# State space loop: the state on all 128 partitions and its product with C as two products on the two halves of the rows

## The diff under test

- ScalarE copies the state in one instruction from all 128 partitions of bank 6 to all 128 of `state`, where it took two of 64 partitions before: heads 0 and 1 stay on rows 0 to 63, heads 2 and 3 on rows 64 to 127.
- The product with C becomes two of 128 columns in place of one of 256: rows 0 to 63 with `cT` into bank 3, rows 64 to 127 with C on those partitions of `xc` into bank 6.
- For that, C of the second 128 tokens of each sequence is also sent through Silu in place on partitions 64 to 127: one more ScalarE instruction for each of the four chunks. In chunks 2 and 3 it also waits for the one that reads the same data.
- `state_y_out` on VectorE reads the two banks with two instructions of 128 elements.
- Bank 3 now has two uses: `state_y(b)` waits until ScalarE has copied out the transposed output of sequence b - 2, and `y_transpose(b)` waits until VectorE has read the product of sequence b + 1.

```diff
--- before.py
+++ after.py
@@ -1025,18 +1025,25 @@
             def bc_out(c):
 
                 t = slice(CHUNK * c, CHUNK * (c + 1))
+                second = lambda x: x.rearrange("p (b i t) -> p b i t", b=2, i=2)[:, :, 1, :]
+                c_here = second(xc[NSTATE:P, 2, t])
                 if c == 2:
                     act.wait_ge(s_conv, 7)
                     a.activation(cT[0:NSTATE, t], xc[NSTATE:P, 2, t], ACT.Silu).then_inc(s_bc, 1)
+                    act.wait_ge(s_bc, 2 * c + 1)
+                    a.activation(c_here, c_here, ACT.Silu)
                     a.activation(xc[0:NSTATE, 2, t], xc[0:NSTATE, 2, t], ACT.Silu).then_inc(s_bc, 1)
                 elif c == 3:
                     act.wait_ge(s_raw, 10)
                     a.activation(cT[0:NSTATE, t], xc[NSTATE:P, 2, t], ACT.Silu, bias=cols[NSTATE:P, 39:40]).then_inc(s_bc, 1)
+                    act.wait_ge(s_bc, 2 * c + 1)
+                    a.activation(c_here, c_here, ACT.Silu, bias=cols[NSTATE:P, 39:40])
                     a.activation(xc[0:NSTATE, 2, t], xc[0:NSTATE, 2, t], ACT.Silu, bias=cols[0:NSTATE, 5:6]).then_inc(s_bc, 1)
                 else:
                     act.wait_ge(s_bcp, c + 1)
                     a.activation(xc[0:NSTATE, 2, t], ps[0:NSTATE, bc_bank(c), :], ACT.Silu,
                                  bias=cols[0:NSTATE, 5:6]).then_inc(s_bc, 1)
+                    a.activation(c_here, second(ps[NSTATE:P, bc_bank(c), :]), ACT.Silu, bias=cols[NSTATE:P, 39:40])
                     a.activation(cT[0:NSTATE, t], ps[NSTATE:P, bc_bank(c), :], ACT.Silu,
                                  bias=cols[NSTATE:P, 39:40]).then_inc(s_bc, 1)
 
@@ -1108,10 +1115,7 @@
                     x_silu(3)
                 if half == 0:
                     act.wait_ge(s_stp, b + 1)
-                    for k in range(2):
-                        ins = a.activation(state[0:NSTATE, b % 2, P * k:P * (k + 1)],
-                                           ps[NSTATE * k:NSTATE * (k + 1), 6, 0:P], ACT.Copy)
-                    ins.then_inc(s_st, 1)
+                    a.activation(state[:, b % 2, 0:P], ps[:, 6, 0:P], ACT.Copy).then_inc(s_st, 1)
                 if p + 2 < 2 * BATCH:
                     decays_out(p + 2)
                 if half and b:
@@ -1557,9 +1561,11 @@
                 dve.wait_ge(s_yip, b + 1)
                 if b >= 2:
                     dve.wait_ge(s_yd2, b - 1)
-                v.tensor_tensor(yst[:, b % 2], ps[:, 6, 0:D_INNER].rearrange("p (h e) -> p h e", e=HEAD3),
-                                dexp[:, 1, b, :].unsqueeze(2).broadcast_to([P, N_HEADS3, HEAD3]),
-                                ALU.mult).then_inc(s_yi, 1)
+                for k, bank in enumerate((3, 6)):
+                    hs = slice(2 * k, 2 * k + 2)
+                    ins = v.tensor_tensor(yst[:, b % 2, hs], ps[:, bank, 0:P].rearrange("p (h e) -> p h e", e=HEAD3),
+                                          dexp[:, 1, b, hs].unsqueeze(2).broadcast_to([P, 2, HEAD3]), ALU.mult)
+                ins.then_inc(s_yi, 1)
 
             def add_d(b):
 
@@ -2185,11 +2191,16 @@
 
             def state_y(b):
                 pe.wait_ge(s_st, b + 1)
-                te.matmul(ps[:, 6, 0:D_INNER], cT[0:NSTATE, SEQ * b + P:SEQ * (b + 1)], state[0:NSTATE, b % 2],
+                if b >= 2:
+                    pe.wait_ge(s_ygT, b - 1)
+                t = slice(SEQ * b + P, SEQ * (b + 1))
+                te.matmul(ps[:, 3, 0:P], cT[0:NSTATE, t], state[0:NSTATE, b % 2, 0:P], start=True, stop=True)
+                te.matmul(ps[:, 6, 0:P], xc[NSTATE:P, 2, t], state[NSTATE:P, b % 2, 0:P],
                           start=True, stop=True).then_inc(s_yip, 1)
 
             def y_transpose(b):
                 pe.wait_ge(s_yg, b + 1)
+                pe.wait_ge(s_yi, min(b + 2, BATCH))
                 if b:
                     pe.wait_ge(s_ygT, b)
                 for k in range(2):
```

## What the kernel has to compute

```python
xBC = _silu(xc.transpose(0, 2, 1) + conv_b)
x = xBC[..., :D_INNER].reshape(b, s, NHEADS, HEADDIM)
Bm = xBC[..., D_INNER:D_INNER + D_STATE]
Cm = xBC[..., D_INNER + D_STATE:]
...
Y_diag = jnp.einsum('bcln,bcsn,bchls,bcshp->bclhp', Cr, Br, L, xs)
decay_states = jnp.exp(A_cum[..., -1:] - A_cum)
states = jnp.einsum('bchl,bcln,bclhp->bchpn', decay_states, Br, xs)
...
Y_off = jnp.einsum('bcln,bchpn,bchl->bclhp', Cr, states, state_decay_out)
y = (Y_diag + Y_off).reshape(b, s, NHEADS, HEADDIM)
y = y + x * D[:, None]
y = y * _silu(z)
y = y * lax.rsqrt(jnp.mean(y * y, axis=-1, keepdims=True) + EPS) * norm_w
return y @ W_out.T
```

## Baseline

| quantity | value |
|---|---|
| median of 3 executions | 481.46 us (481.04 to 483.5) |
| profiled execution, its own time | 480.98 us |
| its span in the profile | 479.3 us |
| TensorE busy | 438.8 us (92%) |
| VectorE busy | 311.0 us (65%) |
| ScalarE busy | 219.7 us (46%) |
| GpSimd busy | 200.6 us (42%) |

### Its profile

One profiled execution on the slowest core, in us unless ns is written; L12 is line 12 of the kernel. 1 busy time (PEld: TensorE's weight loads), 2 busy tenths in 40 slices (PEclk: granted clock), 3 DMA queues, 4 the chain that ended last, 5 costly groups with the idle time before them and its releaser, 6 DMA issues.

```text
span 479.3 us, 7368 instructions
## 1 busy us (share of the span) xinstructions
PE 438.8 (92%) x2535; PEld 316.5 (66%) x2535; DVE 311.0 (65%) x840; ACT 219.7 (46%) x441; POOL 200.6 (42%) x238
## 2 busy tenths in 40 slices
PE   7778899899999899999999989979789999999892
PEld 5447578667787676666666669849454656667772
DVE  1888715279989992333333314878789969977675
ACT  1325642696444356333333322221675973664435
POOL 3796598101107694000000002289670337886424
PEclk9999999999999999999999999999999999999998
DMA  5950000400000000222222000000000000000003
GB/s 133 274 107 1 2 1 1 127 2 1 1 1 1 1 0 1 64 64 63 63 63 65 0 2 1 1 0 3 0 0 1 1 0 1 2 1 1 1 0 88
DMA packets 24813, 13.70 MB, mean 29 GB/s; under 512 B 7101, under 2 KB 24393, under 8 KB 24777
## 3 DMA queue, kind: packets, MB, share of 16 engines
q1 hardware_dynamic: 24776, 13.24, 10.5%
HBM read 12.18 MB, written 1.05 MB: 28 GB/s over the span
## 4 chain that ended last, share of the span: by engine, by line
PE 58%; DVE 19%; ACT 6%; POOL 6%; issue 5%; DMA 2%; SPq 1%; ACTq 0%; POOLq 0%; DVEq 0%
PE ps L1973 6%; PE ps L1935 5%; PE ps L1977 5%; DVE arena_b L1492 4%; PE ps L1774 3%; PE ps L1767 3%; PE ps L2025 3%; PE ps L1831 3%; PE ps L1821 3%; DVE arena_a L1353 2%; PE ps L1813 2%; PE ps L1908 2%; PE ps L2175 2%; DVE bn L1196 2%; PE ps L1651 2%
## 5 line engine op out<-in xcount | busy, mean ns | idle before, releaser
L606 POOL TENSOR_SCALAR rstd<-mv 128x4 f32<-128x4 f32 x32 | 7.8, 244 | 199.9 <-issue 107.0
L1400 DVE TENSOR_TENSOR arena_a<-ps,arena_b 128x320 f32<-128x320 f32 (+1 forms) x64 | 31.4, 491 | 67.3 <-PE ps L1977 53.4
L962 ACT ACTIVATE arena_b<-ps 128x320 f32<-128x320 f32 (+1 forms) x64 | 27.9, 436 | 59.0 <-PE ps L1973 58.8
L1973 PE MATMUL ps<-arena_b,arena_a 128*128 128x320 f32 x128 | 46.1, 443 | 2.2 <-DVE arena_a L1400 1.1
L609 POOL TENSOR_TENSOR rstd<-rstd,mhalf 128x4 f32<-128x4 f32 x32 | 34.8, 1088 | 2.5
L1204 DVE TENSOR_SCALAR x_tok<-x_tok,mv,rstd 128x128 f32<-128x128 f32 x72 | 26.0, 423 | 12.9 <-POOL rstd L609 12.2
L1973 PEld LDWEIGHTS ps<-arena_b,arena_a 128*128 128x128 f32 x128 | 22.9, 189 | 16.6 <-issue 7.0
L1977 PE MATMUL ps<-arena_b,arena_a 128*128 128x320 f32 x96 | 33.7, 432 | 0.0
L1299 DVE SCALAR_TENSOR_TENSOR arena_a<-arena_a 128x128 f32<-128x128 f32 x126 | 33.3, 345 | 0.0
L1194 DVE TENSOR_TENSOR x_tok<-ps,x_tok 128x512 f32<-128x512 f32 x20 | 13.7, 684 | 25.5 <-PE ps L1774 15.2
L1196 DVE BATCH_NORM_STATS2 bn<-x_tok 128x6 f32<-128x128 f32 x128 | 27.9, 281 | 1.1
(11 more groups left out here) (292 smaller groups left out, 1069.7 us busy)
## 6 DMA issues: line engine op xcount, KB each, us to landing
arena_a<-in_L_ffn_w SPq DMA_DIRECT2D x16, 192.0 KB, 2.8
arena_a<-in_L_ffn_w SPq DMA_DIRECT2D x8, 224.0 KB, 2.4
x_tok<-in_L_attn_x SPq DMA_DIRECT2D x4, 256.0 KB, 6.9
arena_a<-in_L_ffn_w SPq DMA_DIRECT2D x32, 32.0 KB, 2.6
out<-x_tok SPq DMA_DIRECT2D x4, 256.0 KB, 2.3
arena_a<-in_L_ffn_w SPq DMA_DIRECT2D x2, 256.0 KB, 6.2
arena_a<-in_L_attn_W_q SPq DMA_DIRECT2D x1, 512.0 KB, 4.8
arena_a<-in_L_attn_W_k SPq DMA_DIRECT2D x1, 512.0 KB, 7.1
```

What stands on the lines that cost most here:

```text
L962: a.activation(esil[dst, n % 2, :], ps[src, 4 + n % 2, 0:HALF_SLOTS], ACT.Silu).then_inc(s_sil, 1)
L1400: v.tensor_tensor(eh[r, e % 2, j, HALF_SLOTS * hb:HALF_SLOTS * (hb + 1)], ps[r, (6 if full else 4) + m % 2, 0:HALF_SLOTS], esil[r, m % 2, ...
L1973: te.matmul(ps[:, 4 + n % 2, 0:HALF_SLOTS], ew13[e % 2][:, at:at + P], rhs, start=True, stop=True).then_inc(s_eh1, 1)
```

## Expected

The prediction took the loop as bounded mostly by TensorE (busy 56.17 of 58.1 us) and its start by a chain through ScalarE. Its terms, 1.3 + 1.2 + 0.3 - 1.5 = +1.3 us, gave 482.8 us, range 480.3 to 485.3.

## On the chip

New time over old: 1.0107, so slower.

In the first comparison the kernel with the change took 486.66 us (median of 4 executions, 485.68 to 488.62) against 481.69 us before (481.04 to 483.5): ratio 1.0107, 95% interval 1.0081 to 1.0134. A second comparison gave 488.16 us (6 executions, 485.25 to 490.5) against 482.05 us, ratio 1.0129 (1.0088 to 1.0171). So the change costs 5 to 6 us. The forecast was 482.8 us in a range of 480.3 to 485.3.

The account below looks back on a forecast made before the run.

Parts of the forecast that it names:

- The extra Silu ahead of the loop: Before the loop: three Silu of 64x256 at 0.35 us each plus a wait of about 0.2 us, together 1.3 us.
- At sequence 4 the product waits 1.2 us for the copy out of bank 3: Sequence 4: state product, starting at 421.70 before, must wait for a copy ending at 422.60; TensorE stalls 1.2 us.
- Waits in the other sequences, 0.3 us: Loop, sequences other than 4: an allowance of 0.3 us in all.
- The halves overlap in part and save 1.5 us over six sequences: Product with C: 0.25 us saved in each of six sequences where TensorE has no slack, 1.5 us in all.
- The sum holds at the clock of the profile before: Whole kernel: the terms sum to +1.3 us, 482.8 us, with no term for a change of TensorE's clock.

## Afterwards

### Why the prediction was wrong

The kernel with the change was 5 to 6 us slower (1.0107 and 1.0129 in two comparisons), and the forecast was 1.3 us, at most 3.8. The step that failed: the prediction counted TensorE's new wait at sequence 4 at its length alone (1.2 us) and had no term for the clock.

The cause has two parts. At full clock the change adds 2.1 us, which is inside the forecast range: 1.4 us of extra Silu ahead of the loop and 1.6 us of waiting at sequence 4, less 0.94 us for the faster products. The other 3 to 4 us come with TensorE's standing idle for 1.5 us at sequence 4. With the wait kept as it was but one unused product put into that idle time, the ratio was 1.0039 (1.0006 to 1.0072). With the copy that TensorE waits for moved earlier, so that the wait is gone, it was 1.0020 (0.9991 to 1.0048). About 2 of the 3 to 4 us go with a lower clock: its mean was 0.981 over ten executions of the kernel with the change, 0.988 with the idle time filled, 0.989 with the copy moved, and 0.989 over 31 executions of the kernel before.

Point by point:

- *The extra Silu ahead of the loop delays TensorE and the first state by 1.3 us.* Right in the total, 1.40 us, in part by luck: the two ahead of the transposes of x cost 0.97 us in place of 0.7 (0.49 us each and not 0.35), the third with its wait 0.43 in place of 0.55. With the Silu alone the kernel before grew by 1.41 us in that layer, ratio 1.0037.
- *At sequence 4 the product waits 1.2 us for the copy out of bank 3.* Right in kind, a little small: TensorE stood still for 1.46 us (1.53 in another execution). With the wait alone in the kernel before, without the extra Silu, it stood still for 1.03 us.
- *Waits in the other sequences, 0.3 us.* They did not add up: both traces show none for bank 3 there, and at full clock sequences 2 and 3 together took 0.26 us less than before.
- *The halves overlap in part and save 1.5 us over six sequences.* Right in kind, too large: 0.42 us in place of 0.63 for the pair, 0.94 us over the loop. With both added waits taken off TensorE's path the layer took 86.19 us in place of 87.13, and the kernel 0.9992 (0.9970 to 1.0015) of before.
- *The sum holds at the clock of the profile before.* This failed. The forecast was worked out from one execution whose mean clock was 0.996, with 1.00 in the loop, and put the effect of the new stall on the clock at nothing. In 31 executions of the kernel before, the mean clock was 0.989, and the kernel with the change ran at 0.981. Over those 31 executions, 0.001 of mean clock goes with 0.27 us, so the difference of 0.008 makes about 2 us by estimate.

Five other kernels came out near their sum at full clock: Silu alone 1.0037 (sum 1.0029), wait alone 1.0024 (1.0024), copy moved early 1.0020 (1.001), both off 0.9992 (0.998), and all of the change with the idle time filled 1.0039 (1.0043). This is a coarse test, since each interval reaches about 0.3% to either side, and the unchanged kernel measured against itself gave 1.0034 (0.9995 to 1.0072). What stands clear of it is that only the kernel whose TensorE stands idle for 1.5 us in the loop is 3 to 4 us above its sum.

What stays open: how the stall at sequence 4 brings the clock down. In no profile did the clock fall right at that wait. The kernel with the change, the one with the copy moved and the one with the idle time filled were also measured on different chips, each beside the kernel before and not beside each other. The kernel before had nearly the same mean clock on all three (0.990, 0.989 and 0.988), which speaks against the chips as the cause but does not exclude them.

In one profile of the kernel with the change the clock fell 9.8 us after the wait, at 433.8 us of the span, just behind a second stall of 1.58 us in which VectorE's product took 2.42 us beside one of GpSimd (its median is 0.69 us). That stall and the slow clock together made 4.8 us. The change does not cause the meeting: those two instructions start 0.03 to 0.05 us apart there in all nine profiles, the unchanged kernel's too, and in eight of them VectorE's took 0.66 us. Whether it goes the other way more often with the change is not known, nor whether it explains what the mean clock leaves over (3 to 4 us against about 2). In the first profile of the kernel with the change, 2.35 us came from ahead of the layer, from a later rise of the clock at the start and falls at 158 and 318 us; the unchanged kernel had falls near the same places in another execution, so that profile alone would have misled.

### What to carry to other kernels

Before a sum of 1 or 2 us is trusted, look at how far executions of the unchanged kernel spread and at their clocks: one profile can be the lucky one. A new use of a bank is a new wait, and it is worth looking for what stands ahead of the releasing instruction on its engine; moving that one copy ahead of a table load brought back 4 to 5 of the 5 to 6 us. Where TensorE has to wait in a stretch that it bounds, filling its idle time with a product that nobody reads is worth a try: here the ratio was 1.0039 with it, and 1.0107 and 1.0129 without.

### What the runs showed of the hardware

- The two products of 64 rows on the two halves of the array, into two banks, ran at the same time: 0.42 us for the pair against 0.63 us for one of twice the columns.
- In the same unchanged instructions the granted clock was 1.00 in one execution and 0.50 in another, from 156, 316 and 405 us of the span. TensorE had just stood idle for 0.89, 1.95 and 0.83 us there; in the execution without these falls it stood idle for 0.89, 1.93 and 0.83 us at the same places.
- VectorE's 128x512 product of two SBUF operands took 0.66 us when it ran beside GpSimd's L727 in one execution (the first profile of the kernel with the change, below), where GpSimd's took 2.47 us. It took 2.42 us in another execution of the same kernel, where GpSimd's took 1.92 us. Both times GpSimd's is shown as starting first, by 0.05 and 0.04 us. Apart, the two take 0.69 and 1.91 us. The Trainium skill, SBUF — State Buffer, section SBUF: two separate sides, says that VectorE with two SBUF inputs and a GpSimd instruction that reads SBUF share a pair of ports as an exclusive lock for the whole instruction; both executions agree with it, in that one of the two took longer. It says too that the one that starts first gets the pair. That fits the second (2.42 us for VectorE's, the later one). In the first GpSimd's is shown as the earlier one and is yet the longer one, which spans of GpSimd are too rough to decide:

```profile
434.36 0.66 DVE L1592 TENSOR_TENSOR arena_b<-arena_b 128x512 f32<-128x512 f32 x1
...
434.31 2.47 POOL L727 TENSOR_TENSOR arena_a<-tri,arena_b 128x1024 f32<-128x1024 f32 x1
```
